# Group normalisation in three runs about a pivot, with the averages ahead of the products and one low term on GpSimd

## The diff under test

- The runs of the group normalisation are chunk 0, chunk 1, and chunks 2 and 3 together, where they were chunks 0 and 1, then 2 and 3.
- The squared distance of each channel's mean is taken from a pivot, the group's average of the first half's means, which TensorE makes as soon as the first half's statistics are there. The average of the means and of the variances no longer waits for the distances; only the last of the accumulated matmuls does. The variance is then the averaged spread less the square of the mean's distance from the pivot.
- The group matrix is loaded ahead of chunk 1, with a semaphore of its own.
- The low term of the K weights of the first pair is made on GpSimd (it was on VectorE); GpSimd's low term of half 0 comes behind it.
- ScalarE and VectorE take their steps in another order, and the matmuls of the prologue are ordered anew: pass 0 of both K tiles first, with matmuls of zeros between them, and the averages of the third run among them.

```diff
@@ -177,16 +177,16 @@
 SPLIT_MEANS = 3
 LAST_PARTS = (slice(0, HALF // 2), slice(HALF // 2, HALF))
-EARLY_WARM_UP = (10, 4)
-WARM_UP_BESIDE_STATISTICS = (2, 3, 2, 2)
-WARM_UP = (3, 9)
+RUNS = ((0,), (1,), (2, 3))
+AGGREGATED, DEVIATED, SPREAD, CENTRED, SQUARED, NEGATED, VARIED, SCALED, SHIFTED = range(1, 10)
+GN_STEPS = SHIFTED
 SCALED_BY_ACT = (1, 2, 3, 7)
 SCALED_BY_DVE = (4, 6, 5)
 XN_HI_ORDER = (0, 1, 2, 3, 4, 6, 5, 7)
+XN_LO_POOL = (0,)
 XN_LO_DVE = (1, 2, 3, 4, 6, 5, 7)
...
@@ -309,6 +309,7 @@
         tile_ps = [fill_ps[0][:, :], fill_ps[1][:, :], pv_ps[:, 0:HALF], pv_ps[:, HALF:L]]
         main_ps = [fill_ps[0][:, :], fill_ps[1][:, :], s_ps[0][:, 0:HALF], s_ps[0][:, HALF:L]]
         rows_ps = s_ps[1][:, 0:HALF]
+        pivot_ps, mean_ps, spread_ps = s_ps[0][:, 0:CH], s_ps[1][:, 0:CH], s_ps[1][:, HALF:HALF + CH]
...
@@ -389,9 +391,9 @@
         @block.sync
         def _(sp):
-            for i in range(2):
-                sp.dma_start(x_in[:, i, :], x[i, :, :]).then_inc(x_loaded[i], 16)
-            sp.dma_start(gmat[:, :], group_mean).then_inc(const_loaded, 16)
+            sp.dma_start(x_in[:, 0, :], x[0, :, :]).then_inc(x_loaded[0], 16)
+            sp.dma_start(gmat[:, :], group_mean).then_inc(gmat_loaded, 16)
+            sp.dma_start(x_in[:, 1, :], x[1, :, :]).then_inc(x_loaded[1], 16)
             sp.dma_start(bias0[:, :, :], vectors0).then_inc(const_loaded, 16)
             sp.dma_start(raw_qk[:, 0, 1, :, :], w_qk[0, 1, :, :, :]).then_inc(k0_loaded, 16)
...
@@ -476,7 +478,10 @@
                     kind, pair, half = t
                     pe.wait_ge(qk_hi, 1 if (kind, pair) == ("K", 0) else 2 * pair + 2)
                     if 1 in passes:
-                        pe.wait_ge(qk_split, 2 * pair + (1 if (kind == "Q") == (pair > 0) else 2))
+                        if (kind, pair) == ("K", 0):
+                            pe.wait_ge(k0_split, 1)
+                        else:
+                            pe.wait_ge(qk_split, 2 * pair + (1 if kind == "K" or pair == 0 else 0))
                     n = 0 if kind == "Q" else P
                     mm = split_product(bank, lambda a, c: wqk[pair][:, a, c, n:n + P],
                                        lambda m, c: xn[:, m, c, cols(half)], steps, lambda c: input_ready(c, half))
...
@@ -600,71 +605,74 @@
             def warm_up(count):
                 for _ in range(count):
-                    pe.matmul(pv_ps[:, HALF:HALF + P], warm[:, :], warm[:, :], start=True, stop=True)
...
+                    pe.matmul(s_ps[0][:, HALF:HALF + P], warm[:, :], warm[:, :], start=True, stop=True)
+            def group_pivot(r):
+                at = slice(RUNS[r][0], RUNS[r][-1] + 1)
+                pe.wait_ge(gmat_loaded, 16)
+                pe.wait_ge(stats_done, 2 * RUNS[r][-1] + 1)
+                pe.matmul(pivot_ps[:, at], gmat[:, :], st[:, at, 0, 1], start=True, stop=True).then_inc(gn_tile, 1)
+            def group_moments(r):
+                at = slice(RUNS[r][0], RUNS[r][-1] + 1)
+                pe.wait_ge(gn_chain, r * GN_STEPS + AGGREGATED)
+                pe.matmul(mean_ps[:, at], gmat[:, :], mv[:, at, 0], start=True, stop=True).then_inc(gn_tile, 1)
+                pe.matmul(spread_ps[:, at], gmat[:, :], mv[:, at, 1], start=True, stop=False)
+                pe.wait_ge(gn_chain, r * GN_STEPS + SPREAD)
+                pe.matmul(spread_ps[:, at], gmat[:, :], dev2[:, at], start=False, stop=True).then_inc(gn_tile, 1)
+            def prologue(tiles, c, *passes):
+                for n in passes:
+                    for t in tiles:
+                        fill_tile(t, [c], (n,))
+            k_first, q_first, q_second, k_second = PROLOGUE
             pe.wait_ge(warm_set, 1)
-            warm_up(EARLY_WARM_UP[0])
+            warm_up(10)
             pe.wait_ge(x_loaded[0], 16)
-            warm_up(EARLY_WARM_UP[1])
-            for n in range(2):
-                pe.wait_ge(stats_done, n + 1)
-                warm_up(WARM_UP_BESIDE_STATISTICS[n])
+            warm_up(2)
+            group_pivot(0)
+            warm_up(2)
+            group_moments(0)
+            warm_up(8)
             pe.wait_ge(x_loaded[1], 16)
-            warm_up(WARM_UP_BESIDE_STATISTICS[2])
...
+            warm_up(2)
+            group_pivot(1)
+            warm_up(2)
+            group_moments(1)
+            warm_up(3)
+            prologue([k_first], 0, 0)
+            warm_up(1)
+            prologue([k_second], 0, 0)
+            warm_up(4)
+            prologue([k_first], 1, 0)
+            warm_up(1)
+            prologue([k_second], 1, 0)
+            group_pivot(2)
             for c in range(2):
-                for t in (three[0], last):
-                    for n in range(2):
-                        prologue([t], c, n)
-            group_means(1)
-            prologue(three[:1], 0, 2)
+                prologue([k_first, k_second], c, 1)
+            group_moments(2)
             for c in range(2):
-                prologue(three[1:2], c, 0)
-            group_spreads(1)
+                prologue([q_first, q_second], c, 0)
+            prologue([k_first], 0, 2)
             for c in range(2):
-                prologue(three[2:], c, 0)
...
+                prologue([q_first, q_second], c, 1)
+            prologue([q_first], 0, 2)
+            prologue([k_second, q_second], 0, 2)
+            prologue([k_first, q_first], 1, 2)
+            prologue([k_second, q_second], 1, 2)
+            for c in range(2, CH):
+                prologue([k_first, q_first], c, 0, 1)
+            for c in range(2, CH):
+                prologue([q_second], c, 0, 1)
+            for t in (k_first, q_first):
                 for c in range(2, CH):
                     prologue([t], c, 2)
-            for t in late:
-                for c in range(2, CH):
-                    for n in range(2):
-                        prologue([t], c, n)
+            for c in range(2, CH):
+                prologue([k_second], c, 0, 1)
+            for t in (q_second, k_second):
                 for c in range(2, CH):
                     prologue([t], c, 2)
...
@@ -971,15 +979,19 @@
             def xn_whole(n):
                 normalised(n // 2, xn_scaled[:, n // 2, cols(n % 2)], n % 2).then_inc(x_scaled_act, 1)
+            act.wait_ge(gn_chain, SHIFTED)
+            xn_high(0)
             qk_weight_high(0, 1)
-            act.wait_ge(gn_chain, GN_STEPS)
-            for n in range(4):
-                xn_high(n)
+            xn_high(1)
+            act.wait_ge(gn_chain, GN_STEPS + SHIFTED)
+            xn_high(2)
+            xn_high(3)
+            xn_whole(1)
+            xn_whole(2)
             qk_weight_high(0, 0)
-            for n in range(1, 4):
-                xn_whole(n)
+            xn_whole(3)
             wv_high(0, 1)
-            act.wait_ge(gn_chain, 2 * GN_STEPS)
+            act.wait_ge(gn_chain, 2 * GN_STEPS + SHIFTED)
             for n in XN_HI_ORDER[4:]:
                 xn_high(n)
             xn_whole(7)
...
@@ -1228,43 +1240,64 @@
             nc.vector.memset(warm[:, :], 0.0).then_inc(warm_set, 1)
             nc.vector.memset(neg_half[:, :], -0.5).then_inc(const_made, 1)
             nc.vector.memset(nf4_zero[:, :], 0.0).then_inc(nf4_zero_set, 1)
-            def statistics(i):
+            def statistics(i, halves=(0, 1)):
                 dve.wait_ge(x_loaded[i], 16)
-                for half in range(2):
+                for half in halves:
                     nc.vector.bn_stats(st[:, i, half, :], x_in[:, i, cols(half)]).then_inc(stats_done, 1)
-                dve.wait_ge(stats_done, 2 * (i + 1))
...
+            def aggregate(r):
+                for i in RUNS[r]:
+                    dve.wait_ge(stats_done, 2 * (i + 1))
+                    ins = nc.vector.bn_aggr(mv[:, i, :], st[:, i, :, :])
+                ins.then_inc(gn_chain, 1)
+            def deviations(r):
+                at = slice(RUNS[r][0], RUNS[r][-1] + 1)
+                dve.wait_ge(gn_tile, 3 * r + 1)
+                dve.wait_ge(gn_chain, r * GN_STEPS + AGGREGATED)
+                nc.vector.tensor_tensor(neg_dev[:, at], pivot_ps[:, at], mv[:, at, 0], ALU.subtract).then_inc(gn_chain, 1)
+                dve.wait_ge(gn_chain, r * GN_STEPS + DEVIATED)
+                for i in RUNS[r]:
+                    ins = nc.vector.scalar_tensor_tensor(out=dev2[:, i:i + 1], in0=pivot_ps[:, i:i + 1], scalar=mv[:, i, 0:1],
+                                                         in1=neg_dev[:, i:i + 1], op0=ALU.subtract, op1=ALU.mult)
+                ins.then_inc(gn_chain, 1)
+            def off_pivots(r):
+                at = slice(RUNS[r][0], RUNS[r][-1] + 1)
+                dve.wait_ge(gn_tile, 3 * r + 2)
+                for i in RUNS[r]:
+                    ins = nc.vector.tensor_scalar(off_pivot[:, i:i + 1], mean_ps[:, i:i + 1], pivot_ps[:, i:i + 1], None, ALU.subtract)
+                ins.then_inc(gn_chain, 1)
+                dve.wait_ge(gn_chain, r * GN_STEPS + CENTRED)
```

(138 more changed lines are left out.)

## The computation

```python
# x: (8, 512, 32, 32) float32; C = 512 channels, L = 1024 positions, 32 groups of 16 channels
def _group_norm(x, w, b):                       # x: (B, C, L)
    xg = x.reshape(B, N_GROUPS, C // N_GROUPS, L)
    mean = jnp.mean(xg, axis=(2, 3), keepdims=True)
    var = jnp.var(xg, axis=(2, 3), keepdims=True)
    xn = ((xg - mean) * jax.lax.rsqrt(var + EPS)).reshape(B, C, L)
    return xn * w[None, :, None] + b[None, :, None]
...
xn = _group_norm(xf, gn_w, gn_b)
qkv = jnp.einsum('oc,bcl->bol', w_qkv, xn) + b_qkv[None, :, None]
q, k, v = ...                                    # 8 heads of 64 channels
weight = softmax(einsum('bct,bcs->bts', q * scale, k * scale), axis=1)
a = einsum('bts,bcs->bct', weight, v)
x = xf + (einsum('oc,bcl->bol', w_proj, a) + b_proj)
# then, on tokens: t += linear attention (layer norm of t); t += two matrices, one in NF4 (layer norm of t)
```

## The kernel as it stood

| what | value |
| --- | --- |
| time, median of 3 runs | 348.18 us (347.72 to 348.34) |
| profiled execution: its time / its span | 348.15 us / 346.1 us (slowest core; all cores 344.9 to 346.1) |
| PE busy | 339.3 us, 98% of the span |
| DVE / ACT / POOL busy | 264.6 / 179.2 / 168.3 us |
| chain that ended last, by engine | PE 88%; DVE 3%; ACT 3%; issue 2%; DMA 2%; POOL 1% |
| granted TensorE clock | 1.00 of full speed on core 1 in every stretch looked at up to 100 us |

### Profiler output for the unedited kernel

One profiled execution on the slowest core, in us unless ns is written; L12 is line 12 of the kernel. 1 busy time (PEld: TensorE's weight loads), 2 busy tenths in 40 slices (PEclk: granted clock), 3 DMA queues, 4 the chain that ended last, 5 costly groups with the idle time before them and its releaser, 6 DMA issues.

```text
span 346.1 us, 5674 instructions; the slowest of 8 cores (344.9 to 346.1 us)
## 1 busy us (share of the span) xinstructions
PE 339.3 (98%) x1982; PEld 236.9 (68%) x1982; DVE 264.6 (76%) x431; ACT 179.2 (52%) x427; POOL 168.3 (49%) x294
## 2 busy tenths in 40 slices
PE   7999999999999999999999999999999999999996
PEld 7777676675555556555355477788888778888785
DVE  2796656878888878677898499879985375489896
ACT  1586466445777768767787835513362232225110
POOL 0325153856877667676446424866091500056520
PEclk9999999999999999999999999999999999999999
DMA  7977000000016000000710015000021000000024
GB/s 178 270 223 244 2 1 2 1 2 0 2 29 217 0 0 3 1 2 0 242 62 2 1 56 188 0 2 0 0 81 44 1 2 0 0 2 0 0 91 153
DMA packets 5787, 18.21 MB, mean 53 GB/s; under 512 B 1024, under 2 KB 1536, under 8 KB 4864
## 3 DMA queue, kind: packets, MB, share of 16 engines
q1 hardware_dynamic: 5760, 17.86, 16.0%
HBM read 15.76 MB, written 2.10 MB: 52 GB/s over the span
## 4 chain that ended last, share of the span: by engine, by line
PE 88%; DVE 3%; ACT 3%; issue 2%; DMA 2%; POOL 1%; SPq 0%; POOLq 0%; DVEq 0%; ACTq 0%
PE fill L451 21%; PE scores L451 19%; PE scores L539 12%; PE pv_ps L552 8%; PE fill L552 8%; PE pv_ps L517 6%; PE pv_ps L451 6%; DMA x_in<-in_x 2%; ACT probs L999 2%; PE fill L517 2%; PE pv_ps L769 1%; DVE neg_max L1173 1%; PE scores L729 1%; PE scores L720 1%; ACT wv L966 0%
## 5 line engine op out<-in xcount | busy, mean ns | idle before, releaser
L999 ACT ACTIVATE probs<-scores,neg_max 128x512 f32<-128x512 f32 x128 | 86.4, 686 | 54.2 <-DVE neg_max L1176 41.0
L1176 DVE TENSOR_REDUCE neg_max<-scores 128x2 f32<-128x1024 f32 x48 | 57.4, 1216 | 15.9 <-PE scores L539 15.6
L539 PE MATMUL scores<-qq,kk 64*128 64x512 f32 x384 | 53.0, 403 | 0.4 <-ACT probs L999 0.2
L539 PEld LDWEIGHTS scores<-qq,kk 64*128 64x128 f32 x384 | 34.3, 184 | 22.7 <-issue 11.8
L1684 POOL TENSOR_TENSOR max_shift<-joint_max,neg_max 128x4 f32<-128x4 f32 x32 | 14.1, 439 | 39.0 <-DVE joint_max L1183 38.8
L552 PE MATMUL pv_ps<-probs,vs 128*64 128x512 f32 x128 | 30.0, 601 | 0.1
L552 PE MATMUL fill<-probs,vs 128*64 128x512 f32 x128 | 29.8, 600 | 0.3 <-POOL vs L1710 0.2
L1780 POOL TENSOR_TENSOR total<-tok 128x512 f32<-128x512 f32 x4 | 6.1, 1520 | 41.9 <-DVE tok L1562 32.1
L1173 DVE TENSOR_REDUCE neg_max<-scores 128x1 f32<-128x512 f32 x32 | 19.9, 684 | 8.4 <-PE scores L539 8.4
L1710 POOL TENSOR_TENSOR vs<-v_sb,factor 128x128 f32<-128x128 f32 x64 | 24.6, 405 | 2.5
L999 ACT ACTIVATION_READ_ACCUMULATOR probs<-scores,neg_max 128x1 f32 x128 | 25.8, 201 | 0.0
(11 more groups left out here) (217 smaller groups left out, 698.5 us busy)
## 6 DMA issues: line engine op xcount, KB each, us to landing
x_in<-in_x SPq DMA_DIRECT2D x4, 512.0 KB, 7.8
raw_qk<-in_w_qk SPq DMA_DIRECT2D x8, 256.0 KB, 14.2
wkv_raw<-in_w_kv SPq DMA_DIRECT2D x1, 2048.0 KB, 9.2
x_res<-in_x SPq DMA_DIRECT2D x4, 512.0 KB, 7.3
out<-tok SPq DMA_DIRECT2D x7, 256.0 KB, 2.2
raw_v<-in_w_v SPq DMA_DIRECT2D x1, 1024.0 KB, 13.5
raw_p<-in_w_proj SPq DMA_DIRECT2D x1, 1024.0 KB, 7.0
nf_q<-in_qidx SPq DMA_DIRECT2D x1, 1024.0 KB, 9.1
```

The source lines that it names most:

```text
L539: mm = pe.matmul(s_ps[half][:, cols(h)], kk[rows, pair % 2, a, s * P:(s + 1) * P], qq[rows, pair % 2, m, cols(half)], start=(n == 0), stop ...
L999: nc.scalar.activation(probs[at][:, h, cols(half)], s_ps[half][:, cols(h)], ACT.Exp, bias=neg_max[:, at, half, h:h + 1], accum_out=row_sum ...
L1176: nc.vector.tensor_reduce(neg_max[:, k % DEEP, half, :], s_ps[half][:, :].rearrange("p (h n) -> p h n", h=2), AX_X, ALU.max, negate=True). ...
```

## Expected

TensorE has hardly a gap from 13.86 us, so the end of the prologue's 48 matmuls counts: from about 26.4 to about 25.9 us, a gain of 0.5 us. Forecast 347.6 us, range 346.7 to 348.6.

## Measured

Change in run time: +0.61%.

The changed kernel took 350.06 us (median of 6 runs, 349.76 to 351.23) against 348.10 us (347.68 to 348.36) for the kernel before beside it: a ratio of 1.0061, with a 95% interval of 1.0045 to 1.0078. It is slower by about 2 us.

The account below looks back on a forecast made before the run.

Parts of the forecast that it names:

- low term of half 3: VectorE in the prologue: it ends at 20.0 to 20.5 us, against 20.2 before, and chunk 0 and 1 work ends then.
- last 24 matmuls: TensorE, chunks 2 and 3 at the prologue's end: dense at 0.227 us each, 5.45 us in all, ending at about 25.9 us.
- The removed weight split: VectorE ahead of the low term of half 3: it loses 0.7 us of work and gains several small operations per run.
- the scale would no longer wait for two low terms: Third run on VectorE: with statistics about 0.7 us earlier, this lets the shift come 1.5 us earlier.
- the work behind the prologue: Softmax chain behind the prologue: the gain of 0.5 us is kept if this chain moves along.
- the statistics of chunk 2: VectorE in the prologue: the change starts the statistics of chunks 2 and 3 about 0.7 us earlier.
- Chunk 0 being ready earlier: Chunk 0 normalised some 3 us earlier, TensorE's first product from 13.86 to about 11 us; alone it gives nothing.
- A limit that didn't hold: ScalarE, V weights first in order, landing at 18.66 us: high terms start at about 19.3 us, a gain of 0.35 us.
- The other side that was named: TensorE's order: third run's averages ahead of Q products, low terms behind the scale; both late, prologue 0.8 us later, 349.0 us; slower 0.16.

## Looking back

### Why the prediction was wrong

The kernel took 350.06 us against 348.10 us; the forecast was 347.6 us, in a range of 346.7 to 348.6, with slower given 16%. The loss lies ahead of the first V product of TensorE, which starts 2.02 us later in the mean of the cores (29.30 against 27.28 us); behind it nothing is lost. The main cause is VectorE's work between chunk 2's statistics and the low term of half 3, which the last 24 matmuls of the prologue stand behind: it takes 8.09 us where it took 6.75, 1.34 us of the 2.02 (parts 1 and 2). The order of the last tiles makes another 0.48 us (part 3), and 0.20 us lie ahead of chunk 2's statistics (part 4). Parts 1 and 3 are shown by undoing them.

1. **The low terms behind a wait, 0.75 us.** The prediction put VectorE's low term of half 3 at 20.0 to 20.5 us, against 20.2 before, and so expected chunks 0 and 1 to be done no later. In the means it went from 19.37 to 20.91 us. The removed weight split (0.7 us) was counted; not counted were VectorE's idle 0.67 us for GpSimd's power, which two low terms had filled before, and the full length of the row of small operations. With the two low terms moved back ahead of the scale, low term 3 came 0.75 us sooner after chunk 2's statistics, and the kernel took 349.04 us. The prediction had noted that the scale would no longer wait for two low terms, and took it for a gain; it is the same exchange seen from the side that doesn't matter. What TensorE waited for next was the low terms, not the shift.

2. **The third run's own operations, 0.4 to 0.6 us.** From the pivot on, VectorE does nine small operations between the statistics and the weight split, in 1.7 us, where four took 0.5 us before. The prediction named them and gave them no size. With the low terms moved back and the old formulas for that run, low term 3 came another 0.57 us sooner and the first V product 0.43 us. The kernel's time didn't fall with it (349.67 us), because later waits and slower last stores took it back; that part is seen in the trace alone.

3. **The order of the last tiles, 0.48 us.** The prediction let the work behind the prologue move along with its end. In the new order the second Q tile ends in the last four matmuls, two before the end, and the second half of the scores waits for its evacuation. The 12 matmuls of the scores take 2.05 us instead of 1.66. With only that order put back the kernel took 349.35 us, and the first V product came 0.49 us earlier.

4. **The front, 0.20 us.** The prediction had the statistics of chunk 2 start 0.7 us earlier; they start 0.20 us later. It said nothing of the moved load. With the group matrix ahead of chunk 1, SyncE issues the chunk 0.47 us later and its statistics start 0.95 us later. In the kernel before that one moved line costs the whole of it: 349.07 us against 348.21, with all that follows 1.0 us later. In the changed kernel most of it is covered, since VectorE has chunk 0's small operations in that time, which wait for TensorE's zeros and end at 7.90 us in the mean; from chunk 1's to chunk 2's statistics it then takes 0.75 us less. With the matrix on a second queue, the four cores whose first load came early had chunk 2's statistics 0.27 us earlier, with no wait for chunk 1 at all. The changed kernel with nothing but the load order undone was not run; it would also have to make the pivot wait for the matrix.

**A term left out of the sum.** Apart from this the prediction set the last 24 matmuls (5.45 us) directly behind the low term of half 3. In the kernel before that low term ends at 20.22 us and the 24 start at 20.90, since the matmuls that read it come first. With these 0.7 us and its own 20.0 to 20.5 us, the sum is 26.2 to 26.7 us against 26.4 before: no gain in the mean. The 0.5 us of gain came from that omission.

**What was right.** The last 24 matmuls of the prologue are dense in both kernels (5.4 us). Chunk 0 being ready earlier gains nothing by itself: its first high term starts 2.5 us earlier in the mean, TensorE's first product only 1.1 us (12.00 against 13.09, where about 11 was forecast), and neither moves the end of the prologue. With both orders put back the kernel took 348.09 us against 347.63, a ratio of 1.0011 (1.0002 to 1.0021), so even then the rest of the change gains nothing.

**A limit that didn't hold.** The prediction had the shift come up to 1.5 us earlier and ScalarE's high terms start no earlier than 19.3 us, since the V weights landed at 18.66 us on one core. After the change they were there by 17.30 us on the slowest core, and ScalarE then idled 1.51 us for the shift. The shift itself came 0.35 us later in the mean (19.19 against 18.84 us). The landing of a load that comes at 18.66 us on one core and by 17.4 us on another is no term of a sum.

**The other side that was named** (the averages ahead of the Q products and the low terms behind the scale, 349.0 us) was the right place for half of it: the low terms; no wait of TensorE for the averages shows. It should have had the larger chance: most of the 0.67 us of idle time could be read off, because in the trace of the kernel before the power took 1.08 us, under the low terms.

### What to carry to other kernels

When an operation that waits for another engine is moved ahead of work that is ready, the in-order engine pays the wait in full; look at what the consumer waits for next, and move the operation only if that is its result. A small load ahead of one that the first computation hangs on is not free: here 64 KB cost 0.9 us in one kernel. But measure it in the kernel that is to keep it, as other work may cover the same time, and did so here. When adding up a chain, check the sum against the kernel before: the rule that gives the new end must also give the old one. Where several cores run the same program, compare the means of all cores by stage: two cores of one execution differed by 1.5 us in the same stage.

### What the runs showed of the hardware

- A 64 KB load between the first two 512 KB loads, in the kernel before, moved the statistics that wait for the second from 7.58 to 8.57 us in the mean of the cores of one execution each, twice the 0.47 us by which its issue moved. In the five changed kernels with that order and one queue they start at 8.20 to 8.53 us, where VectorE's own work holds some of them.
- Within each pair of cores (0 and 1, 2 and 3, 4 and 5, 6 and 7) chunk 0 lands earlier on one than on the other: its statistics start at 4.20 to 4.74 us on one and at 5.62 to 5.80 on the other in the kernel before, at 4.06 to 4.34 and 4.86 to 5.05 after.
- With the 64 KB load on a second queue, four cores, one of each pair, got their first 512 KB at 4.5 us and four at 6.8 to 7.2 us, and the kernel was 1.46% slower than the one before. The Trainium skill, page "DMA: Bandwidth & Descriptors", section "Issuing engines are not separate DMA queues", says that loads from several engines interleave on the same 16 DMA engines and that issuing from several only saves sequencer time. The issue of chunk 1, 0.47 us earlier, agrees; on the four late cores the first load lost over 2 us, and there the measurement decides.
- GpSimd's power of two columns took 1.08 us when VectorE had a weight or low term in work, and 0.70 us with VectorE idle (one column: 0.56 us). On core 5 after the change it starts at 17.68 us and ends at 18.76, which is 0.56 us behind the end of VectorE's weight term (18.20). The Trainium skill, page "SBUF — State Buffer", section "SBUF: two separate sides", describes an exclusive lock between GpSimd and a VectorE operation with two SBUF inputs, in which the later one waits for the whole of the earlier. The longer power agrees with it. VectorE's side doesn't show it: its second low term ran while the power went on, and the two took 1.29 us, as elsewhere. No run here took that overlap away.
- A VectorE operation on one column took 0.20 to 0.23 us with a scalar operand from a tile; without one, 0.14 to 0.17 us on one, two or four columns. So a loop over two columns costs more than the pair at once, 0.35 us against 0.16. The Trainium skill, page "VectorE: DVE Perf Modes", section "The TRN2 errata — SBUF-src ops pay a fixed extra latency per instruction", says that operations that read SBUF are slower by a fixed cost per instruction and not by a factor. The equal times on one to four columns agree.
